# Mirror-sum relu on GpSimd over both parts at once, and the MLP's batch norm folded into its weights

## What was changed

The relu of the mirror sums moves from ScalarE to GpSimd, as one instruction over both parts of a gate tile (512 columns) where ScalarE had two of 256. GpSimd takes the first seven tiles at the start of a round, and the other six between its output chunks. The batch norm ahead of the MLP (`mlp_in`, one ScalarE instruction for each chunk) is gone: once, ahead of the rounds, the first MLP weights are multiplied by a matrix that holds the batch norm's scale on its diagonal and its bias in the column of the pad row, and TensorE then reads the loaded chunk itself. The pad rows of the chunk buffers, which were zero, are now set to one (a further GpSimd pass over the buffers, ahead of the first load).

```diff
+                def gate_relu(m, n):                      # GpSimd
+                    both = ur[:, n % TR, :, 0:X_T[n][1] * NJ]
+                    pool.wait_ge(p2_s.sem, p2_s.done(m, 2 * n + 1))
+                    nc.gpsimd.tensor_scalar(both, both, 0.0, None, ALU.max).then_inc(r2_s.sem, 1)
+
                 def body(f, m, t):                        # GpSimd
+                    if m is not None:
+                        for n in range(X1):
+                            gate_relu(m, n)
                     for k in range(NCH):
+                        if m is not None and X1 + k < NX:
+                            gate_relu(m, X1 + k)
...
-                nc.gpsimd.memset(xmi[:, :, :], 0.0).then_inc(s_init3, 1)
+                nc.gpsimd.memset(xmi[:, :, :], 0.0).then_inc(s_xmi, 1)
+                pool.wait_ge(s_xmi, 1)
+                nc.gpsimd.tensor_scalar(xmi[:, :, :], xmi[:, :, :], c("padone"), None, ALU.add).then_inc(s_init3, 1)
...
-                def mlp_in(f, k):                         # ScalarE
-                    act.wait_ge(xm_in[k % XR], 32 * (XR_N[k % XR] * f + k // XR + 1))
-                    nc.scalar.activation(xn[:, k % 2, :], xmi[:, k % XR, :], ACT.Identity,
-                                         bias=bn_bias[1][:, :], scale=bn_scale[1][:, :]).then_inc(up_in.sem, 1)
...
-                def gate_relu(m, n):                      # ScalarE
-                    cnt = X_T[n][1]
-                    for j in range(2):
-                        act.wait_ge(p2_s.sem, p2_s.done(m, 2 * n + j))
-                        buf = ur[:, n % TR, j, 0:cnt * NJ]
-                        nc.scalar.activation(buf, buf, ACT.Relu).then_inc(r2_s.sem, 1)
...
                 def mlp_up(f, k):                         # TensorE
-                    pe.wait_ge(up_in.sem, up_in.done(f, k))
+                    pe.wait_ge(xm_in[k % XR], 32 * (XR_N[k % XR] * f + k // XR + 1))
...
-                        mm(bank_of["up", HB * k + b][:, 0:CH], w("w1", own)[:, 0:128], xn[own, k % 2, :])\
+                        mm(bank_of["up", HB * k + b][:, 0:CH], w("w1", own)[:, 0:128], xmi[own, k % XR, :])\
...
                 pe.wait_ge(s_psum, len(bank))             # TensorE, ahead of the rounds
+                pe.wait_ge(s_fold, 3)
+                mm(bank[0][:, 0:256], fold[:, :], w("w1")).then_inc(s_fold, 1)
                 pe.wait_ge(s_tw, 32)
+                pe.wait_ge(s_fold, 5)
...
-                        dve.wait_ge(r2_s.sem, r2_s.done(m, 2 * n + j))   # VectorE, the join
+                        dve.wait_ge(r2_s.sem, r2_s.done(m, n))
...
+                nc.vector.tensor_scalar(fold[:, :], c("ident"), bn_scale[1][:, :], None, ALU.mult).then_inc(s_fold, 1)
+                dve.wait_ge(s_fold, 1)                    # VectorE, ahead of the rounds
+                for b in range(2):
+                    own = slice(64 * b, 64 * b + 64)
+                    nc.vector.tensor_copy(fold[own, 64 * b + C:64 * b + C + 1], bn_bias[1][own, :]).then_inc(s_fold, 1)
+                dve.wait_ge(s_fold, 4)
+                nc.vector.tensor_copy(w("w1"), bank[0][:, 0:256]).then_inc(s_fold, 1)
```

More of the change, by code:

```diff
@@ L250, in build @@
         cp_s = step("tokens_moved", NCH, 1)
-        up_in = step("mlp_in_ready", NCH, 1)
         up_ps = step("mlp_up_product", NCH * HB, 1)
@@ L269, in build @@
         p2_s = step("gate_mirror_sums", 2 * NX, 1)
-        r2_s = step("gate_mirror_relu", 2 * NX, 1)
+        r2_s = step("gate_mirror_relu", NX, 1)
         p1_s = step("gate_sums", 2 * NX, 1)
@@ L696, in build @@
             xb = sb("tokens_tail", [128, N], at=part)
-            xn = sb("mlp_in", [128, 2, CH], at=part)
+            fold = sb("bn2_fold", [128, 128], at=part)
+            s_fold = sem("mlp_weights_folded")
             hid = sb("mlp_hidden", [128, 2, HB, CH], at=part)
@@ L716, in build @@
             ob = sb("out_chunk", [128, 2, CH], at=part)
-            s_init3 = sem("round_buffers_zeroed")
+            s_init3 = sem("pad_rows_set")
+            s_xmi = sem("xmid_chunks_zeroed")
             s_psum = sem("psum_zeroed")
@@ L871, in gate @@
                                              scale=w(sc, slice(0, MH))).then_inc(pt_s.sem, 1)
-                def gate_relu(m, n):
-                    cnt = X_T[n][1]
-                    for j in range(2):
-                        act.wait_ge(p2_s.sem, p2_s.done(m, 2 * n + j))
-                        buf = ur[:, n % TR, j, 0:cnt * NJ]
-                        nc.scalar.activation(buf, buf, ACT.Relu).then_inc(r2_s.sem, 1)
                 def gates(m, n):
                     gate(m, n)
-                    if n:
-                        gate_relu(m, n - 1)
                 def mixer_out(m, n):
@@ L915, in body @@
                                 mixer_out(m, k)
-                        if f is not None and n in (3, 4):
-                            mlp_in(f, n - 3)
                     if t is not None:
@@ L931, in body @@
                             ffn_down(t, n - 1)
[L932 to L935, removed]
                     if f is not None:
@@ L987, in mlp_up @@
                         own = slice(64 * b, 64 * b + 64)
-                        mm(bank_of["up", HB * k + b][:, 0:CH], w("w1", own)[:, 0:128], xn[own, k % 2, :])\
+                        mm(bank_of["up", HB * k + b][:, 0:CH], w("w1", own)[:, 0:128], xmi[own, k % XR, :])\
                             .then_inc(up_ps.sem, 1)
                     free("up", HB * k + 2)
-                    mm(bank_of["up", HB * k + 2][:, 0:CH], w("w1")[:, 128:256], xn[:, k % 2, :])\
+                    mm(bank_of["up", HB * k + 2][:, 0:CH], w("w1")[:, 128:256], xmi[:, k % XR, :])\
                         .then_inc(up_ps.sem, 1)
```

## What the kernel has to compute

```python
    # end of the first block: batch norm over the whole batch, then the MLP
    x = shortcut + o
    h = _conv1x1(_bn(x, gamma2, beta2), mlp_w1, mlp_b1)
    h = jax.nn.gelu(h, approximate=False)
    return x + _conv1x1(h, mlp_w2, mlp_b2)
...
    # the mixer: transform over the 3136 tokens, gate, inverse transform
    X = jnp.fft.fft(h, axis=1, norm='ortho')
    rd = jnp.diagonal(r)
    idg = jnp.diagonal(i)
    xr = jax.nn.relu(X.real * rd - X.imag * idg + rb)
    xi = jax.nn.relu(X.imag * rd + X.real * idg + ib)
    y = jnp.fft.ifft(xr + 1j * xi, axis=1, norm='ortho').real.astype(jnp.float32)
```

## The kernel as it stood

| | before |
|---|---|
| device time, median of 3 runs | 3184.23 us (3183.32 to 3185.8) |
| profiled execution, its own time | 3181.88 us |
| profiled execution, span | 3180.2 us |
| PE busy | 2764.8 us (87%) |
| ACT busy | 2068.1 us (65%) |
| DVE busy | 2049.8 us (64%) |
| POOL busy | 481.4 us (15%) |
| mean granted TensorE clock | 0.982 |

### Profiler output for the unedited kernel

One profiled execution on the slowest core, in us unless ns is written; L12 is line 12 of the kernel. 1 busy time (PEld: TensorE's weight loads), 2 busy tenths in 40 slices (PEclk: granted clock), 3 DMA queues, 4 the chain that ended last, 5 costly groups with the idle time before them and its releaser, 6 DMA issues.

```text
span 3180.2 us, 122538 instructions
## 1 busy us (share of the span) xinstructions
PE 2764.8 (87%) x50728; PEld 1929.1 (61%) x50728; DVE 2049.8 (64%) x3858; ACT 2068.1 (65%) x4353; POOL 481.4 (15%) x625
## 2 busy tenths in 40 slices
PE   0089999999999688999898999989998999999886
PEld 0067777777777555664664655646646556566463
DVE  3568888888888624647557557466475574674665
ACT  0067777777777556758658667576586585775764
POOL 3022222222222200001011011010010110100101
PEclk9999999999999899999999999999999999999998
DMA  6822222222222200001010010010010100100001
GB/s 122 140 57 63 63 63 64 66 64 63 63 63 66 88 17 17 13 22 32 4 31 26 9 32 17 18 32 9 26 32 3 32 21 14 32 15 20 21 7 28
DMA packets 146428, 124.83 MB, mean 39 GB/s; under 512 B 106064, under 2 KB 139856, under 8 KB 144336
## 3 DMA queue, kind: packets, MB, share of 16 engines
q1 hardware_dynamic: 137936, 101.19, 14.1%
q0 software_dynamic: 8192, 19.28, 1.9%
HBM read 81.86 MB, written 38.54 MB: 38 GB/s over the span
## 4 chain that ended last, share of the span: by engine, by line
PE 39%; ACT 11%; DVE 10%; issue 4%; DMA 0%; DVEq 0%; POOL 0%; POOLq 0%; ACTq 0%; SPq 0%
PE bank L979 39%; ACT gate_t L869 4%; ACT var_rstd L854 3%; DVE gate_t L1204 2%; DVE ffn_hidden L1240 2%; ACT gate_u L878 2%; DVE gate_u L1200 2%; DVE gated L1214 1%; DVE ffn_y L1236 1%; ACT squares L846 1%; ACT var_rstd L857 1%; ACT mlp_in L834 1%; DVE tokens_front L1229 1%; DVE mixer_tokens L1180 1%; ACT mixer_out L888 1%
## 5 line engine op out<-in xcount | busy, mean ns | idle before, releaser
L815 POOL TENSOR_TENSOR out_chunk<-tokens_tail,ffn_o 128x448 f32<-128x448 f32 x112 | 116.3, 1039 | 1844.1 <-DVE ffn_o L1245 1844.1
L979 PE MATMUL bank<-mlp_in,weights 64*128 64x448 f32 (+1 forms) x672 | 227.9, 597 | 64.5 <-DVE tokens_front L1229 26.0
L625 DVE TENSOR_REDUCE max<-bank 98x16 f32<-98x784 f32 x256 | 248.2, 970 | 42.2 <-PE bank L544 42.2
L628 DVE TENSOR_TENSOR shifted<-bank,max 98x784 f32<-98x784 f32 x256 | 250.0, 976 | 32.8
L979 PEld LDWEIGHTS bank<-forward_twiddles,dft 128*96 128x96 f32 x1600 | 194.7, 165 | 112.0 <-DVE gate_t L1204 61.7
L979 PE MATMUL bank<-forward_twiddles,dft 128*96 128x128 f32 x1600 | 215.9, 278 | 30.5 <-DVE gate_t L1204 21.6
L470 ACT ACTIVATE probsT<-bank 113x392 f32<-113x392 f32 x512 | 229.5, 510 | 16.8 <-PE bank L555 4.5
L869 ACT ACTIVATE gate_t<-bank,weights 96x256 f32<-96x256 f32 (+1 forms) x416 | 207.5, 552 | 46.2 <-PE bank L979 46.2
L1258 DVE SCALAR_TENSOR_TENSOR tokens_tail<-bank,bn_offset_col,tokens_tail 128x490 f32<-128x490 f32 (+1 forms) x112 | 76.4, 683 | 242.5 <-PE bank L979 242.4
L544 PEld LDWEIGHTS bank<-k,q 64*98 64x98 f32 x4096 | 204.1, 163 | 44.0 <-issue 44.0
L979 PE MATMUL bank<-wa,mixer_tokens 128*49 128x96 f32 x4096 | 192.0, 261 | 43.5 <-DVE mixer_tokens L1180 43.5
(11 more groups left out here) (117 smaller groups left out, 5882.0 us busy)
## 6 DMA issues: line engine op xcount, KB each, us to landing
x_stats_in<-x_dram SPq DMA_DIRECT2D x32, 588.0 KB, 9.8
x_group<-x_dram SPq DMA_DIRECT2D x256, 73.5 KB, 2.5
x_residual<-x_dram SPq DMA_DIRECT2D x256, 73.5 KB, 1.9
x_mid<-x_mid_group POOLq DMA_DIRECT2D x256, 73.5 KB, 2.1
xmid_chunk<-x_mid SPq DMA_DIRECT2D x224, 84.0 KB, 2.1
out_dram<-out_chunk SPq DMA_DIRECT2D x224, 84.0 KB, 1.9
forward_twiddles<-twiddles_dram SPq DMA_DIRECT2D x1, 1600.0 KB, 6.6
inverse_twiddles<-twiddles_dram SPq DMA_DIRECT2D x1, 1568.0 KB, 10.4
```

Source lines behind the costliest of these rows:

```text
L625: nc.vector.tensor_reduce(top, src, AX.X, ALU.max).then_inc(mxs.sem, 1)
L628: nc.vector.tensor_tensor(p[0:2 * WT, b, :, :, :, 0:WT].rearrange("p r w s t -> p r (w s) t"), src, top.unsqueeze(3).to_broadcast([2 * WT, ...
L815: nc.gpsimd.tensor_tensor(ob[:, k % 2, :], xb[:, tok], o16[:, k % 2, :], ALU.add)\
L979: return nc.tensor.matmul(dst, lhs, rhs, start=start, stop=stop)
```

## Measured

The kernel needs nearly the same time, 0.25% less.

| | before | changed |
|---|---|---|
| device time, median | 3184.23 us (3181.91 to 3185.82, 7 runs) | 3175.52 us (3170.9 to 3180.99, 7 runs) |
| ratio to before | | 0.9975, 95% interval 0.9964 to 0.9986 |
| profiled execution, span | 3180.2 us | 3179.3 us |
| ACT busy | 2068.1 us | 1894.6 us |
| DVE busy | 2049.8 us | 2091.8 us |

The kernel became 8.7 us faster, not 54. ScalarE lost 173.5 us of work, and almost none of it came off the time. The first two parts, which no edit here touches, vary from one profile to the next: the first transform of the rounds started at 1184.4 us before and at 1191.7 us after. So spans of single profiles are not compared here, but stretches of a round, most of which repeat to 0.1 us.

The account below looks back on a forecast made before the run. The prediction took ScalarE and VectorE, handing tiles to each other, as the bound, not matrix products. It took 3.8 us in each of 14 rounds, 53 us, plus about 1 us net: 3184 - 54 = 3130 us, range 3092 to 3158.

Parts of the forecast that it names:

- its two terms: In each of 14 full rounds: 3 us from the layer-norm stretch and about 1 us beside the MLPs, taken as 3.8 us.
- The gain beside layer norm F: Where the tail's layer norm runs beside the first gates: 3 us a round, at most 3.9 us.
- twelve relus and two norms: ScalarE's relief in the layer-norm stretch: 5.0 + 1.5 = 6.5 us, from 22.58 to about 16.1 us busy.
- The subtraction of busy times: Layer-norm stretch: ScalarE's 22.58 us less VectorE's 18.67 us, 3.9 us at most, with VectorE becoming the limit.
- The MLP stretch: Beside the two MLPs, 49 us: only VectorE's few waits could be gained, about 1 us a round.
- The premise that no matrix product binds where the change acts: Where the change acts, ScalarE and VectorE, handing tiles to each other, were said to bind the kernel.
- The relu was put at 0.65 us: GpSimd's 512-column relu: about 0.65 us, estimated from a 448-column copy of 557 ns, during VectorE's second sums, before the join.
- The strongest way to slower: MLP stretch: GpSimd's six relus each hold VectorE's fp16 operations 1.04 us, adding 87 us, so 3217 us; slower had 0.06.
- The longer set-up: Ahead of the rounds, a GpSimd pass and the fold; with the partial rounds, about 1 us net gain.

## Review

### Why the prediction was wrong

The main cause of the small gain (3184.23 to 3175.52 us, where 3130 had been forecast): ScalarE, which the change relieved by 173.5 us, was not what limited most of the stretches it worked in (beside the MLPs 53% of the chain of waits is TensorE's products), and what it did give was returned beside the MLPs, through GpSimd's relu holding up VectorE's fp16 operations and through TensorE's clock. A full round lost 0.53 us (125.57 to 125.04 us in the mean of 14), where 3.8 us had been forecast (its two terms, 3 and 1 us, add to 4): the stretch beside layer norm F 1.47 us less, the stretch beside the MLPs 1.18 us more, and the stretch behind layer norm A, in which TensorE makes the mixer's input, 0.23 us less.

**The gain beside layer norm F was forecast at 3 us, out of a difference of 3.9 us between ScalarE's and VectorE's busy times. It is 1.47 us.** The direction was right, the size was double. ScalarE lost less than forecast: its busy time in the stretch fell by 4.35 us (21.22 to 16.87), not by the 6.5 us of twelve relus and two norms, as its records overlap (two relus of 416 ns take 0.72 us together, and their neighbours begin before they end). But the gain fell short of that too. With only the batch norm folded the stretch fell by 0.84 us, with only the relu moved by 1.41 us, with both by 1.47 us, and with the relu left out on every engine it stayed there (21.45 us). So it stands on a floor that neither the relu nor the batch norm sets. Before, over 70% of the stretch's chain of waits (followed back from its end, at each step to what released the work) lay on ScalarE. In the changed kernel the chain is this:

```profile
2058.39 0.87 DVE gate_u L1195 x2
2059.26 0.78 DVE gate_t L1199 x2
2060.04 0.84 DVE gate_u L1195 x2
...
2066.19 0.67 DVE gated L1209 x2
...
2068.17 0.79 DVE gate_t L1199 x2
2068.97 0.04 issue
2069.01 7.03 PE bank L971 x58
2076.04 0.02 issue
2076.07 0.64 ACT var_rstd L862
```

For ten microseconds it runs along VectorE's sums and joins, then along 7 us of TensorE's queue, then along the last chunks of the layer norm. TensorE's share of the chain went from 9.7% to 38.0%. The subtraction of busy times assumed that VectorE would then run without a break; it is busy 17.6 us of 21.45.

**The MLP stretch was forecast to give 1 us. It took 1.18 us more in the mean**, and this is made of three parts. The relief of ScalarE is worth 0.41 us: with the relus queued one place earlier on GpSimd, or left out, the stretch is 47.65 us instead of 48.06. The hold-up costs 0.82 us: 48.47 us with the relu as placed, 47.65 with the relus queued one place earlier and nothing else altered; the share of VectorE's fp16 operations ffn_y and ffn_hidden in the stretch's chain of waits went from 8.8% before to 27.3%. The clock costs 0.79 us in the mean: 1.23 us in each of 9 of 14 rounds. The sum, -0.41 + 0.82 + 0.79, is 1.20 us, against 1.18 measured. The last two parts are not independent: without the hold-up a drop of the clock costs 1.6 us (49.26 against 47.65), so moving the relu takes only 0.44 us off a round in which the clock falls.

The premise that no matrix product binds where the change acts does not hold here. The chain of waits of the kernel before has two unbroken runs of TensorE's work in this stretch, which ends at 2122.35 us:

```profile
2092.80 8.75 PE bank L979 x68
...
2105.84 18.83 PE bank L979 x130
```

Together they are 25 of its 48 us, 53% of the chain, and with the relu left out the share is the same; relief of ScalarE or VectorE does not shorten these products. Nor did VectorE run mostly without a break: it was busy 38.19 us of 48.07, and 5 us of its idle time lie in the last 8 us of the stretch, ended by TensorE's products or by ScalarE's output cast.

**The relu was put at 0.65 us and into the time of VectorE's second sums. It takes 1.48 us undisturbed, and beside the MLPs it ran elsewhere.** A 448-column copy of 0.56 us was no measure for a 512-column tensor_scalar. The length did no harm: the joins show no idle time before them. Its place did. In GpSimd's fixed order the relu of a gate tile came after the output chunk and the copy of the step before, which wait for the end of VectorE's work in that step; so it ran not beside the f32 sums but beside the fp16 operations of the next step, and ffn_y went from 0.33 to 0.68 us beside it. The Trainium skill, page "SBUF — State Buffer", section "Who interferes with whom", says that VectorE's copies, casts and tensor_scalar can enter modes that take the port pair shared with GpSimd, and that the later of the two then blocks. The traces agree that the two slow each other here, but not that one stands still until the other ends: two ffn_y operations, of 0.68 and 0.67 us, began and ended within one relu of 1.83 us. Which port they met on, no run shows.

**The strongest way to slower that the prediction named was this mechanism**, at 1.04 us for each of six relus, 87 us in all. It came about, but weaker: VectorE was busy 2.7 us longer in a round, 0.44 us for each relu, and the stretch 0.82 us longer.

**TensorE's clock was not in the prediction at all.** Before, TensorE's waiting beside the MLPs came in two pauses: 1.18 us, ended by ScalarE's output cast (ffn_o), and 1.19 us, ended by VectorE's tokens_front. In the changed kernel it is one wait of 2.64 us on tokens_front. The relu's move makes the one long pause, not the fold: with the move alone it is 2.65 us, with the fold alone there are still two, of 1.18 and 1.73 us. The hold-up of VectorE lengthens it, as without it the pause is 2.22 us. Behind it the granted clock fell to half (1.2 of 2.4 GHz) in 9 of 14 rounds:

```profile
1969.20:1971.80 2.60, 0.02 (x1) 1.00 0.00 0
1972.20:1975.40 3.20, 3.20 (x18) 0.50 0.39 108
1975.60:1979.00 3.40, 3.40 (x37) 1.00 0.00 0
```

Here TensorE does nothing for 2.6 us, then works at half clock, then at full again. Over seven kernels the clock fell in the MLP stretch in 40 of 56 rounds where its longest pause was 2.22 us or more, and in none of 42 where it was 1.73 us or less. With the changed kernel's pause filled by a transform that was due anyway, and nothing else altered, the drops went and the kernel took 3150.91 us (0.989 of before); half of that gain came from the mixer's input, where the drops went too. All 40 drops beside the MLPs begin within 0.6 us of the end of such a pause, but its length alone does not decide. With the relus queued one place earlier, rounds of the same 2.22 us pause came in a fixed turn of three: one with the drop beside the MLPs and at the mixer's input, one with it beside the MLPs alone, one with none. What stays open is what else decides, and why the same 2.71 us pause ahead of the mixer's input lowers the clock in 11 rounds of one kernel and in none of another.

**The longer set-up, counted with the partial rounds at 1 us less together, indeed cost nothing**: from the issue of the first twiddle load to the first transform of the rounds it is 84.6 us before (1099.8 to 1184.4 us) and 84.1 us after (1107.6 to 1191.7 us). From there to the next round's first transform it is 113.1 us before and 112.5 us after, and from the first transform behind the full rounds to the end 124.8 and 124.4 us. So this term was about right.

The two parts of the change are worth unlike amounts: the fold alone took the kernel to 3159.24 us (0.9921), the relu's move alone, in the order given, to 3188.69 us (1.0013). Of the fold's 1.56 us a round only 0.84 us, in the layer-norm stretch, is ScalarE's relief; the rest is fewer drops of the clock at the mixer's input, 5 instead of 11, which stay unexplained.

### What to carry to other kernels

A difference of busy times between the relieved engine and the next was no estimate of the gain here: 3.9 us by subtraction, 1.47 us measured, as the engines hand tiles back and forth. Follow the chain of waits to see which engine comes next; making one part alone, and leaving the work out altogether, shows where the floor is. When work goes to GpSimd, read what VectorE does at the moment at which its queue order will let it run, not at the moment at which its input is ready: one place in the queue was worth 0.82 us a round at full clock here. And look at what a faster engine does to TensorE's pauses: here two short ones gave way to a long one, and the clock took 0.79 us a round in the mean where the relief beside the MLPs gave 0.41.

### What the runs showed of the hardware

With the relus queued one place earlier, where nothing lengthens them, GpSimd's tensor_scalar over 96x512 f32 took 1.48 us and over 96x256 0.88 us, so 2.3 ns for each of the further 256 columns. A copy of 128x448 f32 on GpSimd took 0.56 us, 1.25 ns a column with its start; VectorE's copy of 128x512 f32 out of a PSUM bank took 0.69 us, 1.34 ns a column. The Trainium skill, page "GPSIMD Engine Reference", section "4.1 Engine selection", has operations with one input at roughly line rate. That agrees with the copy here, not with the tensor_scalar.

The hold-up goes both ways and depends on the operation. Beside fp16 operations of VectorE the relu itself grew from 1.48 to 1.83 us. VectorE's join, f32 with both inputs in SBUF, was not held up, as the timeline of the layer-norm stretch of the changed kernel shows:

```profile
2063.25 1.48 POOL L812 TENSOR_SCALAR gate_u<-gate_u 96x512 f32<-96x512 f32 x1 [0.80 <-DVE gate_u L1195]
...
2063.87 0.75 DVE L1209 SCALAR_TENSOR_TENSOR gated<-gate_t,gate_u 96x256 f32<-96x256 f32 x2
```

The two joins lie wholly within the relu and take 0.75 us together. In the mean a join took 414 ns in the changed kernel and 413 ns in the kernel before, without any relu on GpSimd, and the relu here keeps its 1.48 us. The section of the Trainium skill on who interferes with whom, in "SBUF — State Buffer", has a VectorE instruction with two SBUF inputs contend with a GpSimd one that reads SBUF. The measurement differs from that here.
